# Norm statistics as rows: 32x32 block turns on the vector engine and a DMA spread in place of four-column products

## The edit

It acts on the tails of stages 1, 2 and 3; the last groups of stages 2 and 3 and all of stage 0 keep the old form. `var` becomes four products with a stationary operand of 32 columns, which put the variances of 128 tokens each as a row, repeated in 32 partitions, into a quarter of T. `ve` turns the 128x128 in blocks of 32x32 to SBUF, after which four strided columns hold all 512 variances, and adds epsilon there. `pow` works on those four columns. A new step `rt` turns the blocks back into rows, and SP spreads the four rows over 128 partitions by four DMAs. `bc` falls away on PE. `xo` multiplies by the spread copy in SBUF, and is hooked later; in stage 2 the router's first steps follow it to later units.

```diff
@@ -160,7 +160,7 @@
 
 
 TAIL1_END = (("h1", 0), ("d0", 1), ("h2", 1), ("d1", 2), ("d2", 4), ("r", 6), ("sq", 6), ("var", 9), ("ve", 9),
-             ("pow", 9), ("bc", 13), ("xo", 13))
+             ("pow", 9), ("rt", 12), ("xo", 22))
 TAIL2_END = (
     (("y0", 11), ("y1", 11), ("wo0", 12), ("wo1", 13), ("wo2", 14), ("wo3", 15), ("r", 17), ("sq", 17), ("var", 19),
      ("ve", 19), ("pow", 19), ("bc", 23), ("xo", 23), ("logit", 26), ("sig", 26), (0, 27), (1, 29), (2, 31), (3, 33),
@@ -227,8 +227,8 @@
 TAIL2_AT = (
     ("y0", ("num", 0, 1)), ("y1", ("num", 0, 2)), ("wo0", ("U", 0, 0)), ("wo1", ("U", 0, 1)), ("wo2", ("kv", 2, 1)),
     ("wo3", ("kv", 2, 3)), ("r", ("kT", 2, 0)), ("sq", ("kT", 2, 1)), ("var", ("num", 1, 1)), ("ve", ("num", 1, 1)),
-    ("pow", ("num", 1, 1)), ("bc", ("num", 1, 3)), ("xo", ("num", 1, 3)),
-    ("logit", ("kv", 3, 0)), ("sig", ("kv", 3, 1)), (0, ("kT", 3, 0)), (1, ("num", 2, 0)), (2, ("num", 2, 1)),
+    ("pow", ("num", 1, 1)), ("rt", ("num", 1, 3)), ("xo", ("kv", 3, 1)),
+    ("logit", ("kv", 3, 3)), ("sig", ("kT", 3, 0)), (0, ("kT", 3, 1)), (1, ("num", 2, 0)), (2, ("num", 2, 1)),
     (3, ("num", 2, 2)), (4, ("num", 2, 3)), (5, ("den", 2, 0)), (6, ("U", 2, 0)), (7, ("U", 2, 1)),
     (8, ("num", 3, 1)), ("cwT", ("num", 3, 3)), ("cw", ("den", 3, 0)),
 )
@@ -291,10 +291,10 @@
 TAIL = (
     (),
     (("h1", 2), ("d0", 6), ("h2", 0), ("d1", 1), ("d2", 2), ("r", 3), ("sq", 1),
-     ("var", 2), ("ve", 0), ("pow", 1.5), ("bc", 6), ("xo", 0)),
+     ("var", 2), ("ve", 0), ("pow", 1.5), ("rt", 4), ("xo", 14)),
     tuple((name, LOOP2.index(u)) for name, u in TAIL2_AT),
     (("h1", 0), ("d0", 2), ("h2", 2), ("d1", 1.5), ("d2", 2.5), ("r", 2), ("sq", 3),
-     ("var", 3.5), ("ve", 0.5), ("pow", 0), ("bc", 6), ("xo", 0)),
+     ("var", 3.5), ("ve", 0.5), ("pow", 0), ("rt", 3), ("bc", 0), ("xo", 12)),
 )
 SLOTS = (tuple(slice(k, min(k + 5, NPAIR[0] + 1)) for k in range(0, NPAIR[0] + 1, 5)),
          tuple(slice(k, min(k + 3, NPAIR[1] + 1)) for k in range(0, NPAIR[1] + 1, 3)))
@@ -302,6 +302,21 @@
 DRAIN = ("h1", "d0", "h2", "d1", "d2")
 
 ROUTE_OPS = ((2, 3, 3, 1, 1, 1, 3, 3, 4), (4, 3, 3, 3, 2, 1, 3, 3, 4))
+
+
+def turned(stage, g):
+
+    return stage > 0 and not (stage >= 2 and g == NG - 1)
+
+
+def turned_before(stage, g):
+
+    return NG * (stage - 1) + g - (stage == 3)
+
+
+def spread_before(stage, g):
+
+    return g if stage == 0 else NG + (stage == 3)
 
 
 def following(stage, g):
@@ -516,6 +531,10 @@
         ogb = sq
         w_mean = sb("w_mean", [P, NPAIR[0] + 1])
         var = sb("var", [P, NC])
+        var_turned, rstd_turned, rstd_rows = sb("var_turned", [P, CH]), sb("rstd_turned", [P, CH]), sb("rstd_rows", [P, CH])
+        var_col = var_turned[:, :].rearrange("p (q j) -> p q j", j=32)[:, :, 0]
+        rstd_col = rstd_turned[:, :].rearrange("p (q j) -> p q j", j=32)[:, :, 0]
+        rstd_wide = sb("rstd_wide", [P, GROUP])
         rstd = sb("rstd", [P, NC])
         minus_half = sb("minus_half", [P, NC])
         sg = [sb(f"sg{i}", [P, NC, RG, 8]) for i in range(2)]
@@ -596,6 +615,9 @@
         c_kT, c_mask = sem("c_kT_ready"), sem("c_masked_ready")
         c_num, c_yn, c_add = sem("c_numerator_ready"), sem("c_numerator_read"), sem("c_state_added")
         d_den = [sem(f"c_denominator_rows_stored{b}") for b in range(2)]
+        d_rows = sem("rstd_rows_spread")
+        t_vt, t_rt = sem("t_var_turned"), sem("t_rstd_turned")
+        init_turned = sem("rstd_turned_zeroed")
         d_rb = [sem(f"c_denominator_rows_spread{b}") for b in range(2)]
         c_den = sem("c_denominator_step")
         c_empty = {"er": c_er, "v": c_v, "kT": c_kT, "mask": c_mask, "den": c_den, "add": c_add}
@@ -700,6 +722,12 @@
                         hook(u)
 
             def tail(stage, g, par, k):
+                if k == "rt" and turned(stage, g):
+                    sp.wait_ge(t_rt, turned_before(stage, g) + 1)
+                    sp.wait_ge(t_xo, tails(stage, g))
+                    for c in range(NC):
+                        sp.dma_start(rstd_wide[:, c * CH:(c + 1) * CH],
+                                     rstd_rows[32 * c:32 * c + 1, None, :].to_broadcast([1, P, CH])).then_inc(d_rows, 16)
                 if k == "xo" and stage == 3:
                     sp.wait_ge(*stored(3, g))
                     sp.dma_start(out[:, cols(g)], XT[:, cols(g)]).then_inc(d_out, 16)
@@ -1023,8 +1051,14 @@
                     else:
                         pe.wait_ge(t_r, n + 1)
                     pe.wait_ge(t_sq, n + 1)
-                    variance(t_var)
-                elif k == "bc":
+                    if turned(stage, g):
+                        for c in range(NC):
+                            last = pe.matmul(T[32 * c:32 * c + 32, 0:CH], mean_w[:, 0:32], sq[:, c * CH:(c + 1) * CH],
+                                             start=True, stop=True)
+                        last.then_inc(t_var, 1)
+                    else:
+                        variance(t_var)
+                elif k == "bc" and not turned(stage, g):
                     pe.wait_ge(t_rs, n + 1)
                     spread(t_bc)
                 elif k == "logit":
@@ -1586,10 +1620,25 @@
                                              in1=sums_in(stage, g)[:, :], op0=ALU.mult, op1=ALU.add).then_inc(t_r, 1)
                 elif k == "ve":
                     dve.wait_ge(t_var, n + 1)
-                    dve.tensor_scalar(var[:, :], T[:, 0:NC], 1e-5, None, ALU.add).then_inc(t_ve, 1)
+                    if turned(stage, g):
+                        dve.transpose(var_turned[:, :], T[:, 0:CH]).then_inc(t_vt, 1)
+                        dve.wait_ge(t_vt, turned_before(stage, g) + 1)
+                        dve.tensor_scalar(var_col, var_col, 1e-5, None, ALU.add).then_inc(t_ve, 1)
+                    else:
+                        dve.tensor_scalar(var[:, :], T[:, 0:NC], 1e-5, None, ALU.add).then_inc(t_ve, 1)
+                elif k == "rt" and turned(stage, g):
+                    if turned_before(stage, g) == 0:
+                        dve.wait_ge(init_turned, 1)
+                    dve.wait_ge(t_rs, n + 1)
+                    dve.transpose(rstd_rows[:, :], rstd_turned[:, :]).then_inc(t_rt, 1)
                 elif k == "xo":
-                    dve.wait_ge(t_bc, n + 1)
-                    dve.tensor_tensor(XT[:, cols(g)], r[:, :], T[:, :], ALU.mult).then_inc(t_xo, 1)
+                    if turned(stage, g):
+                        dve.wait_ge(d_rows, 64 * (turned_before(stage, g) + 1))
+                        spread_rstd = rstd_wide
+                    else:
+                        dve.wait_ge(t_bc, spread_before(stage, g) + 1)
+                        spread_rstd = T
+                    dve.tensor_tensor(XT[:, cols(g)], r[:, :], spread_rstd[:, :], ALU.mult).then_inc(t_xo, 1)
                 elif isinstance(k, int):
                     route(i, rn, k)
 
@@ -1718,11 +1767,16 @@
                     pool.tensor_tensor(rstd[:, :], var[:, :], minus_half[:, :], ALU.pow).then_inc(a_rs, 1)
                 elif k == "pow":
                     wait_apart(pool, t_ve, n + 1, passed_pool)
-                    pool.tensor_tensor(rstd[:, :], var[:, :], minus_half[:, :], ALU.pow).then_inc(t_rs, 1)
+                    if turned(stage, g):
+                        pool.tensor_tensor(rstd_col, var_col, minus_half[:, :], ALU.pow).then_inc(t_rs, 1)
+                    else:
+                        pool.tensor_tensor(rstd[:, :], var[:, :], minus_half[:, :], ALU.pow).then_inc(t_rs, 1)
 
             pool.memset(rbias[1][:, :], PAD).then_inc(init_pool, 1)
             pool.memset(minus_half[:, :], -0.5).then_inc(init_half, 1)
+            pool.memset(rstd_turned[:, :], 0.0).then_inc(init_turned, 1)
             pool.wait_ge(init_half, 1)
+            pool.wait_ge(init_turned, 1)
             schedule(pool, main, tail)
 
 
```

## The computation

```python
def _layernorm(x, axis=-1, eps=1e-05):
    m = jnp.mean(x, axis=axis, keepdims=True)
    v = jnp.var(x, axis=axis, keepdims=True)
    return (x - m) / jnp.sqrt(v + eps)
...
    x = L0_attn_x
    x = _layernorm(x + _L0_attn_ref(x, ...), axis=-1)
    x = _layernorm(x + _L0_ffn_ref(x, ...), axis=-1)
    x = _layernorm(x + _L1_attn_ref(x, ...), axis=-1)
    x = _layernorm(x + _L1_ffn_ref(x, ...), axis=-1)
    return x
```

## Where the time went without the edit

| before | value |
|---|---|
| median of 3 runs | 1411.58 us (1407.26 to 1411.66) |
| profiled execution, its own time | 1408.64 us |
| its span in the trace | 1406.9 us |
| PE busy | 1313.0 us, 93% |
| DVE busy | 861.0 us, 61% |
| ACT busy | 628.7 us, 45% |
| POOL busy | 382.7 us, 27% |
| the chain that ended last, by engine | PE 73%, DVE 13%, issue 7%, ACT 3%, POOL 3%, DMA 1% |

### Its profile

One profiled execution on the slowest core, in us unless ns is written; L12 is line 12 of the kernel. 1 busy time (PEld: TensorE's weight loads), 2 busy tenths in 40 slices (PEclk: granted clock), 3 DMA queues, 4 the chain that ended last, 5 costly groups with the idle time before them and its releaser, 6 DMA issues.

```text
span 1406.9 us, 28336 instructions
## 1 busy us (share of the span) xinstructions
PE 1313.0 (93%) x11314; PEld 945.9 (67%) x11314; DVE 861.0 (61%) x2073; ACT 628.7 (45%) x1140; POOL 382.7 (27%) x350
## 2 busy tenths in 40 slices
PE   6988898789999999999999999999999996899997
PEld 4656666567777777767766666666666674577775
DVE  4677777687655655555447575747475747555553
ACT  4433334254554555465435353535353433344443
POOL 1111211165565555640000000000000000356564
PEclk9999999899999999999999999999999998999999
DMA  7000000100000000000211010111020111000000
GB/s 254 2 1 1 1 2 1 46 1 2 0 1 0 1 0 1 1 1 25 74 43 47 23 48 23 44 27 45 25 46 25 39 36 46 1 8 16 8 16 15
DMA packets 27802, 35.05 MB, mean 25 GB/s; under 512 B 4016, under 2 KB 25528, under 8 KB 26936
## 3 DMA queue, kind: packets, MB, share of 16 engines
q1 hardware_dynamic: 27672, 33.25, 8.4%
HBM read 29.05 MB, written 4.19 MB: 24 GB/s over the span
## 4 chain that ended last, share of the span: by engine, by line
PE 73%; DVE 13%; issue 7%; ACT 3%; POOL 3%; DMA 1%; DVEq 0%; POOLq 0%; SPq 0%; ACTq 0%
PE bank L715 12%; PE bank L717 11%; PE bank L716 11%; PE bank L917 4%; PE bank L1015 4%; PE bank L764 4%; PE bank L895 4%; PE bank L908 3%; PE bank L975 3%; PE bank L848 3%; PE bank L936 2%; PE bank L969 2%; PE bank L881 2%; PE bank L929 2%; DVE top L1507 1%
## 5 line engine op out<-in xcount | busy, mean ns | idle before, releaser
L1387 DVE TENSOR_TENSOR ft<-fs,bank 128x512 f32<-128x512 f32 x192 | 132.1, 688 | 185.2 <-PE bank L717 183.3
L1155 ACT ACTIVATE fs<-bank 128x512 f32<-128x512 f32 x208 | 124.4, 598 | 265.9 <-PE bank L717 265.9
L1618 POOL TENSOR_TENSOR h_lo<-y_or_h,h_hi 128x512 fp32r<-128x512 f32 x144 | 185.6, 1291 | 195.6 <-ACT h_hi L1077 195.2
L717 PE MATMUL bank<-x_hi_r,w_lo 128*128 128x512 f32 x480 | 189.9, 396 | 0.0
L1180 ACT ACTIVATE fs<-bank 128x512 f32<-128x512 f32 x128 | 76.7, 599 | 174.8 <-PE bank L717 174.7
L1425 DVE TENSOR_TENSOR probs<-bank,cst 128x512 f32<-128x512 f32 x128 | 82.2, 685 | 70.7 <-PE bank L895 70.4
L1300 DVE TENSOR_TENSOR probs<-bank,cst 128x512 f32<-128x512 f32 x128 | 85.1, 687 | 63.9 <-PE bank L764 62.7
L1612 POOL TENSOR_TENSOR x_lo<-XT,x_hi_r 128x512 fp32r<-128x512 f32 x24 | 30.8, 1285 | 339.2 <-ACT x_hi_r L1067 339.2
L717 PEld LDWEIGHTS bank<-x_hi_r,w_lo 128*128 128x128 f32 x480 | 90.5, 189 | 21.5
L1618 POOL TENSOR_TENSOR h_lo<-probs,h_hi 128x512 fp32r<-128x512 f32 x64 | 82.9, 1295 | 76.9 <-ACT h_hi L1077 76.8
L715 PE MATMUL bank<-x_hi_r,w_hi 128*128 128x512 f32 x208 | 92.3, 444 | 3.6 <-DVE probs L1387 2.6
(11 more groups left out here) (233 smaller groups left out, 2969.8 us busy)
## 6 DMA issues: line engine op xcount, KB each, us to landing
arena<-den_rows SPq DMA_DIRECT2D x32, 256.0 KB, 5.3
w_ffn<-den_rows SPq DMA_DIRECT2D x32, 256.0 KB, 5.5
w_ffn<-in_w SPq DMA_DIRECT2D x1, 3264.0 KB, 20.9
den_rows<-rden SPq DMA_DIRECT2D x32, 64.0 KB, 1.5
out<-XT SPq DMA_DIRECT2D x8, 256.0 KB, 2.1
XT<-in_x SPq DMA_DIRECT2D x1, 1792.0 KB, 9.0
w_ffn<-in_w SPq DMA_DIRECT2D x1, 1728.0 KB, 12.9
arena<-in_w SPq DMA_DIRECT2D x1, 1536.0 KB, 6.6
```

Of the source, the lines that this page charges most:

```text
L717: return pe.matmul(out_, w_rest, x, start=False, stop=stop)
L1155: act.activation(fs[:, s % 2, :], bank[s % 2][:, :], ACT.Silu).then_inc(f_s[i], 1)
L1387: dve.tensor_tensor(dst, fs[:, s % 2, :], bank[2 + s % 2][:, :], ALU.mult).then_inc(f_t[i], 1)
L1618: pool.tensor_tensor(h_lo[:, s % 3, :], fh[s % 3], h_hi[:, s % 3, :].bitcast(F32), ALU.subtract).then_inc(f_hl[i], 1)
```

## Measured

New time over old: 1.058, so slower.

The changed kernel takes 1491.22 us (median of 4 runs, 1488.56 to 1493.16), the kernel before 1411.62 us in the runs beside it. The ratio is 1.058, with a 95% interval of 1.055 to 1.060: slower by some 80 us. The profiled execution has a span of 1491.4 us.

What follows compares the result with a forecast made beforehand. PE was taken to bound the kernel; 1.7 us saved in each of 22 groups (37 us), 41 us with seven waits of 0.59 us, less 4 us for DVE and router: 1411.6 - 41 + 4, about 1374 us, range 1364 to 1396.

Steps and rivals of the forecast that it cites:

- the price of the four DMAs: Norms' tails: four DMAs move 256 KB, as one denominators' spread does in 5.3 us, so the multiplication should seldom wait.
- A second step: Last multiplication on DVE in the changed norms: hooked roughly 7 to 8 us after the turn.
- The rival named: DMAs land late, DVE stands 4 us in each of 22 groups: 88 less 41, about 1459 us; slower had chance 0.07.
- What PE saves: Spreading products and old variance leave PE: about 1.7 us per group, 37 us in 22 groups, 41 with stage 3's waits.
- The spread's weight loads: Spreading products on PE: claimed to cost 0.97 us of weight loads per group, which the change removes.
- the 0.59 us of waiting for the power in stage 3: Before the spreading products, PE first idles 0.59 us for the power on POOL; seven such waits saved.
- the new variance: Variance product on PE: four parts go to different bank quarters and overlap, so two passes take some 0.2 to 0.3 us.
- The 4 us taken off: Allowance of 4 us for DVE work ahead of what PE needs and for tighter router steps in stage 2.

## Looking back

### Why the prediction was wrong

**The main cause.** The forecast was 1374 us (1364 to 1396), faster with a chance of 0.89; measured were 1491 us. The step that failed is the price of the four DMAs that spread a norm's rows over the partitions: "together they move 256 KB, as one spread of denominators does in 5.3 us", so that the last multiplication on DVE would seldom wait. The last of the four landed 10.3 to 10.7 us after the turn of the rows, and DVE stood 94.9 us in the 22 changed norms. The size in KB was right and the comparison wrong: the denominators' spread reads DRAM, while each of the new DMAs reads one SBUF partition 128 times, and ran at 22 to 28 GB/s. With nothing changed but the source, 128 partitions in place of one (which leaves most of the scaling out), the kernel took 1378.7 us: 112 us of the loss hang on the single source partition. Whether the partition itself or the port in front of it sets the rate, no run told apart. With the rows sent through DRAM and the computation whole it took 1377.0 us.

**A second step, smaller.** The multiplication was said to be hooked 7 to 8 us after the turn. DVE came to it 8.0 to 8.1 us after the turn in seven norms of stage 1 only, and 4.6 to 5.7 us after it in the other 15. That made the stands in these 15 norms 4.6 to 5.7 us long, against 2.2 to 2.4 us in the seven. With fast transfers it did no harm: with the rows through DRAM DVE stood 0.47 us in one norm of the 22.

**How 10 us become 114.** Per group, the changed kernel takes 1.4 us more in stage 1, 7.7 in stage 2 and 6.9 in stage 3 than the kernel with the rows through DRAM; times 8, 7 and 7 groups that is about 113 us. In stage 1 DVE stood 2.3 us and PE could make up part. In stages 2 and 3 it stood about 5 us and PE ran dry: in stage 2 at the router's product, which reads what the late multiplication writes (39.0 us in 7 norms), in stage 3 at a product that needs DVE's next results (30.9 us in 7). In stage 3 PE then worked some 6 us at the 1.2 GHz level; in stage 2 the mean granted clock of a group fell to 0.95. Over the whole trace PE idled 168.9 us against 91.2 with the rows through DRAM, and was busy 1322.5 us against 1283.7 with the same 11138 products: of 116 us between the two profiled spans some 78 are idle time, and most of the other 39, it seems, the same work at a lower clock (mean granted clock 0.94 against 0.98; in stage 1, where the clock stayed full, the busy time hardly rose). A further path shows only when the wait is taken away and the slow DMAs are left: 1404.4 us, 26 us above the run with fast DMAs, because the denominators' rows queued behind them.

**The rival named.** The prediction named this outcome as the strongest way to the other side, 4 us of standing in each group and about 1459 us, but gave slower a chance of only 0.07. The path was right; the stands were 4.3 us on average (94.9 over 22), and what was missing from its sum was the low clock after those of stages 2 and 3.

**What PE saves.** Put at 1.7 us per group and 2.3 in stage 3. With the rows through DRAM the groups shrank by 1.2 us in stage 1, 1.4 in stage 2 and 1.8 in stage 3, about 32 us in all where 41 were forecast. The mechanism was right, the size off by a good fifth. Lines of the kernel before show two of the reasons (start, duration, engine, line, operation, shapes, number; in brackets the idle time before and what ended it):

```profile
424.63 0.40 PE L717 MATMUL bank<-h_hi,w_lo 128*128 128x512 f32 x1
424.86 1.06 PE L975 MATMUL bank<-cst,rstd 128*128 128x128 f32 x8
425.68 0.48 PE L715 MATMUL bank<-x_hi_r,w_hi_first 128*128 128x512 f32 x1
...
1290.51 1.16 PE L975 MATMUL bank<-cst,rstd 128*128 128x128 f32 x8 [0.29 <-POOL rstd L1721]
```

First, busy time was taken for cost. The spread's weight loads last 0.97 us, but its neighbours start 1.05 us apart where they otherwise start 0.23 us apart, so it cost 0.82 us, and the old variance, with 1.04 us between its neighbours, 0.81. Second, the 0.59 us of waiting for the power in stage 3 were idle time of the weight loads; PE itself idled 0.29 us. Third, the new variance, put at 0.2 to 0.3 us, costs 0.45: its four parts do overlap, but 0.36 and 0.20 us pass without a weight load before it and behind it. For stage 1 these figures give 0.82 + 0.81 - 0.45, about 1.2 us, as measured.

**DVE and the router.** The 4 us taken off for turns on DVE and for the tighter router steps do not show: a turn takes 0.31 us, and with the rows through DRAM PE idles 0, 1.6 and 0.03 us in a group of stages 1, 2 and 3, where it idled 0, 1.5 and 0.3 us before. With fast DMAs the kernel is 33 to 35 us faster than before.

### What to carry to other kernels

Price a DMA by where its source lies, not by its KB alone: one row in one SBUF partition, read 128 times, was slow here, and a store of 2 KB to DRAM with a spread from there took half as long in spite of the extra trip. Where an in-order engine waits for a DMA ahead of what PE needs, the hook must be later than the landing with some room, and the distance has to be read in every stage: here it was 8 us in one and 5 us in the others. A stand that leaves PE idle for about 5 us is paid for again in PE's clock. To price what is taken from a full PE, measure the gap between the neighbours of the piece, less their usual spacing, not its busy time.

### What the runs showed of the hardware

- Four DMAs of 64 KB from a single source partition each ran at 22 to 28 GB/s, one after another, over 9 us, with one short peak of 81 GB/s where the source changed from partition 32 to 64; the same number and size of packets from 128 partitions reached 119 to 131 GB/s and were through in 3 us. One DMA of 256 KB that reads a row of 2 KB in DRAM 128 times landed in 3.2 us.
- A DMA queue that is busy with slow transfers holds up others issued on it later: the issue of a store of 64 KB rose from 0.33 to 2.00 us, and the time to the issue of what waited for its landing from 1.5 to 6.8 us.
- In stage 3, PE idle for 4.84 us was followed by about 6 us at a granted clock of 0.50, 13 products in place of 25. A stand of 2.3 us of DVE in stage 1, which left PE idle for about 1.3 us per group, drew no fall: the clock stayed at 1.00.
